# Transposing the short attention units on TensorE, and alternating long and short units

## The edit

`PERM` now takes the lengths by turns: 16, 1, 15, 2, 14, 3, ... 9, 8 blocks. Units with at most 8 blocks (`via_pe`) are transposed by TensorE into PSUM bank 6, two units after their scores, and copied by VectorE to `ptr`, three units after; the others go by DMA as before. The Q projection uses bank 7 alone, a fill ends at the boundary of a half head at most once per unit, and ScalarE copies the finished half out before the exponential of the same unit. The fill ends at unit 228 instead of 232, and is brought forward from the 13th unit of a pair instead of the 15th.

```diff
--- before.py
+++ after.py
@@ -38,7 +38,7 @@
     return slopes
 
 
-PERM = list(range(NT))
+PERM = [15 - s // 2 if s % 2 == 0 else s // 2 for s in range(NT)]
 SLOPES32 = np.asarray(_alibi_slopes(NH), dtype=np.float32)
 CONST_VALS = [EPS, -0.5, SCALE, -1.0, 1.0 / H, -3.0e38, 1.0, 0.0]
 
@@ -107,26 +107,42 @@
     s_qk, s_exp = nc.alloc_semaphore("s_qk"), nc.alloc_semaphore("s_exp")
     s_ri = nc.alloc_semaphore("s_ri")
     s_tr, s_at = sems("tr", 4), sems("at", 2)
+    s_tp, s_te = nc.alloc_semaphore("s_tp"), nc.alloc_semaphore("s_te")
     s_pv, s_ae = nc.alloc_semaphore("s_pv"), nc.alloc_semaphore("s_ae")
 
 
     NPRE = 5
+    NPET = 8
     QB = 3
     QS = 4
     NFIL = (NH - NPRE) * 2 * IC
     NUN = 256
 
     def fill_to(u):
-        if u >= 232:
+        if u >= 228:
             return NFIL
-        goal = int(round(NFIL / 232.0 * u))
-        if u % 16 >= 14:
+        goal = int(round(NFIL / 228.0 * u))
+        if u % 16 >= 12:
             goal = max(goal, (2 * (u // 16 + 2) - NPRE) * 2 * IC)
         return min(goal, NFIL)
 
-    q_lo = [fill_to(u) for u in range(NUN)]
-    q_hi = [fill_to(u + 1) for u in range(NUN)]
+    q_lo, q_hi = [0] * NUN, [0] * NUN
+    pos = 0
+    for u in range(NUN):
+        q_lo[u] = pos
+        pos = max(pos, min(fill_to(u + 1), (pos // IC + 1) * IC))
+        q_hi[u] = pos
     q_done = [range(q_lo[u] // IC, q_hi[u] // IC) for u in range(NUN)]
+    n_pe, n_dma = [0] * (NUN + 1), [[0] * (NUN + 1) for _ in range(4)]
+    for u in range(NUN):
+        on_pe = PERM[u % 16] < NPET
+        n_pe[u + 1] = n_pe[u] + on_pe
+        for i in range(4):
+            n_dma[i][u + 1] = n_dma[i][u] + (not on_pe and u % 4 == i)
+
+    def via_pe(v):
+        return PERM[v % 16] < NPET
+
 
     width = [128 * (PERM[u % 16] + 1) for u in range(NUN)]
     wide = [w > 1024 for w in width]
@@ -189,6 +205,7 @@
             return ps[:, b * 512:(b + n) * 512]
 
         vtp = ps[:, 0:2 * 512].bitcast(BF16)
+        tp_b = ps[:, 6 * 512:7 * 512].bitcast(BF16)
 
         def qhead_evac(e, src, qh):
             i, half = qh // 2, qh % 2
@@ -232,12 +249,12 @@
             e.dma_start(bp[:, 1], BPAIR[1]).then_inc(s_bp[1], 16)
             for v in range(NUN + 16):
                 p = v // 16 - 1
-                if v < NUN:
+                if v < NUN and not via_pe(v):
                     k = PERM[v % 16] + 1
                     e.wait_ge(s_exp, v + 1)
                     if v >= 4:
                         e.wait_ge(s_pv, v - 3)
-                    if v == 0:
+                    if v < 4:
                         e.wait_ge(s_kv, 2)
                     e.dma_start_transpose(
                         ptr[:, v % 4, 0:128 * k].rearrange(
@@ -355,17 +372,32 @@
                         if ic == 0:
                             if half == 0:
                                 e.wait_ge(s_qw[i % QB], 16 * qw_cnt[i])
-                            e.wait_ge(s_qe, 2 * i + half - 1)
-                        mm = e.matmul(bank(6 + half), qwb[:, i % QB, ic, :],
+                            e.wait_ge(s_qe, 2 * i + half)
+                        mm = e.matmul(bank(7), qwb[:, i % QB, ic, :],
                                       xown[:, ic, half * 512:(half + 1) * 512],
                                       start=ic == 0, stop=ic == IC - 1)
                         if ic == IC - 1:
                             mm.then_inc(s_qmm, 1)
+                if 0 <= u - 2 < NUN and via_pe(u - 2):
+                    v = u - 2
+                    e.wait_ge(s_exp, v + 1)
+                    if n_pe[v] > 0:
+                        e.wait_ge(s_te, n_pe[v])
+                    else:
+                        e.wait_ge(s_qe, 8)
+                    for k in range(PERM[v % 16] + 1):
+                        mm = e.transpose(tp_b[:, k * 128:(k + 1) * 128],
+                                         pbuf[v % 4][:, k * 128:(k + 1) * 128],
+                                         ident[:])
+                    mm.then_inc(s_tp, 1)
                 if 0 <= u - 5 < NUN:
                     v = u - 5
                     g, c = v // 4, v % 4
                     t = PERM[v % 16]
-                    e.wait_ge(s_tr[v % 4], 16 * (v // 4 + 1))
+                    if via_pe(v):
+                        e.wait_ge(s_te, n_pe[v + 1])
+                    else:
+                        e.wait_ge(s_tr[v % 4], 16 * n_dma[v % 4][v + 1])
                     if c == 0 and g >= 2:
                         e.wait_ge(s_ae, g - 1)
                     if v == 0:
@@ -422,6 +454,14 @@
                             bp[:, p % 2, S - w + 1024:S], -1.0, stat[:, sl, 0:1],
                             ALU.add, ALU.min, stat[:, sl, 1:2]
                         ).then_inc(s_skb, 1)
+                if 0 <= u - 3 < NUN and via_pe(u - 3):
+                    v = u - 3
+                    w = width[v]
+                    e.wait_ge(s_tp, n_pe[v + 1])
+                    if v >= 4:
+                        e.wait_ge(s_pv, v - 3)
+                    e.tensor_copy(ptr[:, v % 4, 0:w],
+                                  tp_b[:, 0:w]).then_inc(s_te, 1)
                 if u >= 9 and u % 4 == 1:
                     g = (u - 9) // 4
                     e.wait_ge(s_pv, 4 * g + 4)
@@ -448,6 +488,14 @@
             for u in range(NUN):
                 w = width[u]
                 sl = u % 3
+                for qh in q_done[u]:
+                    qq = 2 * NPRE + qh
+                    e.wait_ge(s_qmm, qq + 1)
+                    if qq // 4 >= QS:
+                        e.wait_ge(s_qk, 16 * (qq // 4 - QS + 1))
+                    dst, src = qhead_evac(e, bank(7), qq)
+                    e.activation(dst, src, AF.Copy,
+                                 scale=SCALE).then_inc(s_qe, 1)
                 if wide[u]:
                     e.wait_ge(s_skb, n_wide[u])
                     m = stat[:, sl, 1:2]
@@ -455,20 +503,14 @@
                     e.wait_ge(s_ska, u + 1)
                     m = stat[:, sl, 0:1]
                 if u >= 4:
-                    e.wait_ge(s_tr[u % 4], 16 * (u // 4))
+                    if via_pe(u - 4):
+                        e.wait_ge(s_tp, n_pe[u - 3])
+                    else:
+                        e.wait_ge(s_tr[u % 4], 16 * n_dma[u % 4][u])
                 e.activation(pbuf[u % 4][:, 0:w], sbs[:, sl, 0:w], AF.Exp,
                              bias=m, scale=-1.0,
                              accum_out=srow[:, u % 16:u % 16 + 1]
                              ).then_inc(s_exp, 1)
-                if u >= 1:
-                    for qh in q_done[u - 1]:
-                        qq = 2 * NPRE + qh
-                        e.wait_ge(s_qmm, qq + 1)
-                        if qq // 4 >= QS:
-                            e.wait_ge(s_qk, 16 * (qq // 4 - QS + 1))
-                        dst, src = qhead_evac(e, bank(6 + qh % 2), qq)
-                        e.activation(dst, src, AF.Copy,
-                                     scale=SCALE).then_inc(s_qe, 1)
 
     NHRES = 16
     _hres_guard = nc.sbuf_tensor("hres", [128, NHRES, NTOK], BF16)
```

## The computation

```python
def attn(x, Wq, Wkv, Wo):                 # x: 4 x 2048 x 4096, 32 heads of 128
    q = (x @ Wq).reshape(B, S, 32, 128)
    k, v = split(x @ Wkv)                 # one K and one V head for all Q heads
    scores = einsum('bqhd,bkd->bhqk', q, k) * 128 ** -0.5
    scores = where(causal, scores + slopes * (pos_k - pos_q), -inf)
    return einsum('bhqk,bkd->bqhd', softmax(scores), v).reshape(B, S, H) @ Wo

x = layernorm(x + attn(x, Wq, Wkv, Wo))
x = layernorm(x + (silu(x @ Wgate) * (x @ Wup)) @ Wdown)   # inner size 11008
```

## Where the time went without the edit

| | before |
|---|---|
| time, median of 3 runs | 5342.16 us (5338.98 to 5343.41) |
| the profiled execution, its own time | 5350.36 us |
| its span on the slowest core (core 5) | 5348.8 us |
| spans of the 8 cores | 5318.9 to 5348.8 us |
| granted clock of the 8 cores | 0.955 to 0.959 |
| TensorE matmuls busy | 4864.0 us, 91% of the span |
| VectorE busy | 1007.0 us, 19% |
| ScalarE busy | 524.5 us, 10% |

### Its profile

The page is one execution under the profiler, slowest core; times in us unless marked ns, Lnnn a source line. Parts: engine busy times, 40 slices in busy tenths (PEclk is TensorE's granted clock), DMA queues, the critical chain, the costliest instruction groups (busy, mean ns, idle before and its releaser), DMA issues. The chain is left out here.

```text
span 5348.8 us, 58165 instructions; the slowest of 8 cores (5318.9 to 5348.8 us)
## 1 busy us (share of the span) xinstructions
PE 4864.0 (91%) x23728; PEld 2243.6 (42%) x23728; DVE 1007.0 (19%) x1419; ACT 524.5 (10%) x735; POOL 189.2 (4%) x362
## 2 busy tenths in 40 slices
PE   7898888799739999999999999999989999999990
PEld 3444444344314444444444444444434444444440
DVE  0355546122250000000000000000011011111107
ACT  0344445000000000000000000000000000000000
POOL 1000000000000000000000000000000000000000
PEclk9999998899869999999999999999999999999995
DMA  9999997766454444444444444444458888888887
GB/s 150 166 180 178 173 160 156 182 156 148 123 149 73 72 78 87 89 86 83 82 87 89 89 88 83 82 85 89 89 122 217 217 226 215 211 215 213 199 211 258
DMA packets 503670, 756.23 MB, mean 141 GB/s; under 512 B 342129, under 2 KB 342130, under 8 KB 460146
## 3 DMA queue, kind: packets, MB, share of 16 engines
q0 software_dynamic: 51552, 356.54, 39.3%
q1 hardware_dynamic: 435730, 337.25, 23.0%
q10 hardware_dynamic: 16128, 58.73, 3.0%
HBM read 952.14 MB, written 77.07 MB: 192 GB/s over the span
## 5 line engine op out<-in xcount | busy, mean ns | idle before, releaser
L698 PE MATMUL ff_ps<-x2bf,gub 128*128 128x512 bf16 x5504 | 2089.2, 380 | 105.0 <-DVE x2bf L660 105.0
L703 PE MATMUL ff_ps<-x2bf,upb 128*128 128x512 bf16 x5504 | 2089.1, 380 | 0.0
L834 PE MATMUL d_ps<-hin,dwb 128*128 128x512 bf16 x4480 | 968.2, 379 | 0.0
L698 PEld LDWEIGHTS ff_ps<-x2bf,gub 128*128 128x128 bf16 x5504 | 539.2, 98 | 758.3 <-issue 110.7
L703 PEld LDWEIGHTS ff_ps<-x2bf,upb 128*128 128x128 bf16 x5504 | 539.1, 98 | 651.1 <-issue 3.4
L834 PEld LDWEIGHTS d_ps<-hin,dwb 128*128 128x128 bf16 x4480 | 438.4, 98 | 528.5
L532 PE MATMUL wo_ps<-attnT,owb 128*128 128x512 bf16 x2048 | 445.5, 381 | 32.6 <-DMA attnT<-attn_sp 32.6
L672 DVE TENSOR_TENSOR hb<-sgb,ff_ps 128x1024 bf16<-128x1024 f32 x70 | 85.5, 1221 | 1848.4 <-ACT sgb L724 1848.4
L359 PE MATMUL ps<-xown,qwb 128*128 128x512 bf16 x1728 | 422.0, 387 | 0.0
L459 ACT ACTIVATE pb<-sbs,stat 128x128 bf16<-128x128 f32 (+15 forms) x256 | 307.0, 1199 | 441.1 <-DMA ptr<-pb 224.1
L532 PEld LDWEIGHTS wo_ps<-attnT,owb 128*128 128x128 bf16 x2048 | 200.8, 98 | 277.1 <-issue 38.2
(11 more groups left out here) (105 smaller groups left out, 1343.8 us busy)
## 6 DMA issues: line engine op xcount, KB each, us to landing
hin<-h_sp SPq DMA_DIRECT2D x560, 256.0 KB, 5.8
gub<-GATE POOLq DMA_DIRECT2D x86, 1024.0 KB, 9.1
upb<-UPW POOLq DMA_DIRECT2D x86, 1024.0 KB, 15.1
dwb<-DWT POOLq DMA_DIRECT2D x80, 1024.0 KB, 10.4
owb<-OWT POOLq DMA_DIRECT2D x32, 1024.0 KB, 10.0
qwb<-QW POOLq DMA_DIRECT2D x30, 1024.0 KB, 10.8
xar<-xa_sp ACTq DMA_DIRECT2D x48, 512.0 KB, 5.1
h_sp<-hb SPq DMA_DIRECT2D x70, 256.0 KB, 11.2
```

The costliest lines, as they stand in the source:

```text
L698: e.matmul(ff_ps[:, gbase + seg * 512: gbase + (seg + 1) * 512], gub[:, j % 2, ic, :], x2bf[:, ic, seg * 512:(seg + 1) * 512], start=st, s ...
L703: mm = e.matmul(ff_ps[:, ubase + seg * 512: ubase + (seg + 1) * 512], upb[:, j % 2, ic, :], x2bf[:, ic, seg * 512:(seg + 1) * 512], start= ...
L834: mm = e.matmul(d_ps[:, ocl * NTOK + seg * 512: ocl * NTOK + (seg + 1) * 512], dwb[:, gb % 2, j - jb * JB, ocl * 128:(ocl + 1) * 128], hsr ...
```

## A guess before measuring

The full DMA was taken to keep TensorE idle in the attention loop: 637 us of TensorE work plus 60 us of remaining waits and low clock make about 697 instead of 775, 78 less, so 5264 us, range 5225 to 5315.

## On the chip

About level: a run takes 0.28% less time than it did.

| | before | changed |
|---|---|---|
| median of nine runs, those at a lower clock included | 5349.98 us | 5331.57 us |
| lowest run | 5337.59 us | 5326.94 us |
| ratio changed to before, 95% interval | | 0.9972 (0.9959 to 0.9986) |
| the profiled execution, its own time | 5350.36 us | 5329.4 us |
| its span on the slowest core | 5348.8 us (core 5) | 5327.8 us (core 3) |

The change makes the kernel 0.28% faster, about 15 us of 5342, where 78 us were forecast. Some executions of every kernel here ran with one die at a lower clock; all comparisons but the medians of this table leave them out.

The account below looks back on a forecast made before the run.

Parts of the forecast that it names:

- The loop waits for a DMA that is full, and taking 36 of 136 blocks off it relieves it: Attention loop, 175 to 950 us: DMA share 0.93 while TensorE idles; the change should drop that share by about a fifth.
- Alternating long and short units removes the bunching at the end of a pair: Attention loop: with long and short units by turns, transposes no longer bunch at a pair's end; no separate time given.
- The transposes add 31 us to TensorE: Attention loop: 576 added PE transposes cost 31 us, raising TensorE's need from 606 to 637 us.
- VectorE's copies fit, about 5 us of them a pair: Attention loop: about 5 us of added copies a pair fit, as VectorE is busy 388 of 732 us.
- The single Q bank costs up to 20 us: Attention loop: some tenths of a us of TensorE at each of 54 changes of half, up to 20 us in all.
- I estimate that 60 us of waits and low clock stay of the 169: Attention loop of 775 us: 169 us are idle time, low clock and short gaps beyond TensorE's 606; 60 should stay.
- Against it stood that TensorE waits for the exponential, the copies and the emptied Q bank, 130 us in all: Short units: 31 us transposes plus 130 us waits against 120 us DMA relief, kernel 5383 us; chance of slower 0.07.
- The later stages keep their time: After the attention loop: the stages take as long as before.

## Looking back

### Why the gain came, and why it was 15 us and not 78

**The main cause.** The change does what it was priced for on the DMA, and spends most of it elsewhere. Call rest what the attention loop takes beyond TensorE's own work at full clock: idle time, low clock, gaps. Transposing the short units on TensorE was worth 44 us: with every transpose back on the DMA and all else of the change kept, the kernel took 1.0054 (1.0037 to 1.0071) of before, where the whole change takes 0.9972 (0.9959 to 0.9986). Where the loop has matmuls of the Q projection as filler (Q matmuls), these transposes took 89 us off the rest, from 153 to 64. Against that stand 31 us of transposes on an engine that is full there (doubling them lengthened the loop by 27 us) and 7 us more rest at the end of the loop. All else that came with the change, the order, one PSUM bank for the Q projection instead of two, and a fill that ends four units earlier, cost 29 us by the same ratio; the order alone took 1.0013, so that most of the 29 us belongs to the other two, which no run separates. And the end of the loop, where no Q matmuls are left, is a serial chain that the change does not relieve: its rest was 46 us before and is 51 after. On the slowest cores the loop went from 774.3 to 752.2 us, on the median of the eight cores from 761 to 747.

**Step by step.**

- *The loop waits for a DMA that is full, and taking 36 of 136 blocks off it relieves it.* Right. The DMA share from 200 to 932 us went from 0.93 to 0.74, the idle time of TensorE ahead of the product with V from 78 to 12 us, the granted clock from 0.94 to 0.97, and from 0.96 to 1.00 up to the last Q matmul. With all transposes back on the DMA and the rest of the change kept, TensorE waited 75.5 us for it again and the kernel was 1.0054 (1.0037 to 1.0071) of before. Here the Trainium skill, "VectorE: DVE Perf Modes", under "Rules for kernel authors", says to use TensorE for a 128x128 transpose if a PSUM destination is fine, and the crossbar DMA otherwise. This case agrees in the new order of lengths (0.9972 against 1.0054). In the old order it does not: 1.0110 with TensorE's transposes against 1 without, of which 0.4% may be the one Q bank and the changed fill, as in the new order.
- *Alternating long and short units removes the bunching at the end of a pair.* The mechanism was wrong. With the new order alone TensorE still waited 91 us for transposes and the kernel took 1.0013 (0.9994 to 1.0031) of before. The order is worth its place for another reason, which the prediction did not see: with one PSUM bank for transposes, short units in a row make TensorE wait for VectorE's copy of the unit before (46 us up to the last Q matmul, 25 after it), and the changed kernel in the old order took 1.0110 of before. No run had a second bank for transposes. "Perfetto Trace Analysis" of the Trainium skill, under "Matmuls", advises that independent groups rotate through different PSUM banks so that the copying out of one overlaps the next; the 46 us agree with it.
- *The transposes add 31 us to TensorE.* Right in size: 27 us of loop time for the same amount once more.
- *VectorE's copies fit, about 5 us of them a pair.* Right for the new order where Q matmuls fill in: 7 us of waits for them there, and 3.6 us of copies a pair. At the end of the loop they lie on the chain, and TensorE waited 11 us for them. The copy of 1024 columns took 0.69 us, that of 128 columns 0.22 us.
- *The single Q bank costs up to 20 us.* Within that as far as the waits show: TensorE waited 11.4 us for it. With all transposes by DMA it waited 16.0 us, and that kernel is 0.4%, 22 us, slower than the one with the order alone; the fill is changed in it too, and no run tried the bank by itself.
- *"I estimate that 60 us of waits and low clock stay of the 169."* This is the step that failed. The 169 us are the rest of the whole loop; 115 us of it stayed, so that 53 us went instead of 109. The prediction gave no reason for the 60 and treated the 169 us as one kind. By the trace 46 of them lay in the last 74 us, after the last Q matmul, where TensorE waited only 9 us for the DMA. Had both parts shrunk as forecast, 43 us would have stayed beside the Q matmuls and 16 after them; 64 and 51 stayed. So about 34 of the missing 55 us are the end of the loop and about 21 lie before it, where the one Q bank, the changed fill and the new order first raised the rest from 122 to 153 us. At the end VectorE's reductions, its copy, TensorE's transposes and product and the next scores follow each other, 6.1 us for two units: a unit cost 3.1 us before, 3.0 in the changed kernel, and 2.6 with all transposes by DMA in the new order. Moving the end of the fill shows what the stretch costs: from unit 228 to 236 the loop lost 13.5 us and the kernel came to 0.9945 (0.9925 to 0.9964), back to 212 the loop gained 20 us and the kernel took 1.0009 (0.9972 to 1.0045). The row of that stretch was at hand before the change: TensorE 48 of 74 us busy at a granted clock of 0.70, with a DMA share of 0.69.
- *Against it stood that TensorE waits for the exponential, the copies and the emptied Q bank, 130 us in all.* It did not come: 1, 18 and 11 us over the whole loop, at a granted clock of 1.00 up to the last Q matmul.
- *The later stages keep their time.* Right: from the last product with V to the end 4399 us before, 4401 us after.

The four units by which the change shortens the fill (228 instead of 232) cost it about 6 us, an estimate from the net 1.5 us that a unit cost when the end of the fill was moved. What is not settled: how much of the 64 us beside the Q matmuls could still go. 43 are waits, spread over four sources of 7 to 12 us, and no run took one of them away alone. Nor was the single Q bank tried alone on the kernel before; its price rests on the waits and on two kernels that differ in the end of the fill as well.

### What to carry to other kernels

Split a loop into the stretches that have filler work and those that have not before pricing what a relief gives back: a wait that ends last in one stretch says nothing of the other. Work moved to the full engine is paid at its full price, so the relief must be larger than that work; here, with all else kept, it was 89 us against 27 beside the Q matmuls, and none at the end. Price what has to come along as well, here one Q bank fewer and an earlier end of the fill: together with the order it cost 29 us. When transposes go through one PSUM bank, the order of the units must leave a step between two users of that bank, and filler matmuls should last as long as the dependences allow.

### What the runs showed of the hardware

The transposing DMA is dear in DMA time for its bytes. Taking 36 of 136 blocks a pair off it lowered the bytes of its queue by 98.34 - 81.79 = 16.6 MB and its share by 19% of 732 us, 139 us: 119 GB/s over 16 engines. The queue of the Q weights, which was busy 20.7% for 24.45 MB, moved 161 GB/s by the same count. These are estimates: the queue of the transposes also carries the bias and the stores of the results, of which two more fell into the stretch of the changed kernel, and the two queues ran side by side, so that each figure holds some waiting for the other.

A wait of TensorE for a transposing DMA was up to 22.4 us long in the kernel with all transposes by DMA in the new order, and up to 6.5 us in the kernel before; what made it so long in one place was not followed up.
